# Routing the two choices of a column of tokens in separate steps among the experts' tiles

### Which function is being tuned?

```
x = x + ga * attention(layernorm(x) * (1 + ca) + sa)          # x: 8 x 512 x 128
h = layernorm(x) * (1 + cb) + sb
logits = h @ router_w.T                                       # 8 experts
topk_values, topk_indices = top_k(logits, 2)
weights = softmax(topk_values)
expert_out[e] = gelu(h @ w1[e].T + b1[e]) @ w2[e].T + b2[e]   # 128 -> 512 -> 128
x = x + gb * sum over the 2 choices of weights * expert_out[choice]
```

### Which lines change?

The sixteen routes among the tiles are issued one at a time. Before, a pair (both choices of a column) followed the scatters of tiles 2, 5, 14 and 17 for the seventh batch, and those of tiles 26, 27, 29 and 31 for the eighth. After, a single route follows each of the scatters of tiles 2, 4, 6, ..., 16 and each of those of tiles 26, 27, 28, ..., 33. Their number, their data and their order are the same.

```diff
-        def route(eng, b, t):
+        def route(eng, b, t, choices=(0, 1)):
 
             p = b % 2
             eng.wait_ge(slot_own, START + slot_ops(b + 1))
-            for k in range(2):
+            for k in choices:
                 eng.indirect_dma_start(h_sorted, bass.IndirectOffsetOnAxis(ap=slot[p][:, k, t:t + 1], axis=0),
                                        hs[p][:, t, :], None).then_inc(routed[p], 16)
...
-        ROUTE_SEVENTH_AT = {2: 0, 5: 1, 14: 2, 17: 3}
-        ROUTE_LAST_AT = {26: 0, 27: 1, 29: 2, 31: 3}
+        ROUTE_SEVENTH_AT = {2 + 2 * n: (n // 2, n % 2) for n in range(2 * T)}
+        ROUTE_LAST_AT = {26 + n: (n // 2, n % 2) for n in range(2 * T)}
...
                     if t in ROUTE_SEVENTH_AT:
-                        route(eng, LAST - 1, ROUTE_SEVENTH_AT[t])
+                        rows_of, choice = ROUTE_SEVENTH_AT[t]
+                        route(eng, LAST - 1, rows_of, (choice,))
                     if t in ROUTE_LAST_AT:
-                        route(eng, LAST, ROUTE_LAST_AT[t])
+                        rows_of, choice = ROUTE_LAST_AT[t]
+                        route(eng, LAST, rows_of, (choice,))
```

### Where does the old version spend its time?

The page is one execution under the profiler, slowest core; times in us unless marked ns, Lnnn a source line. Parts: engine busy times, 40 slices in busy tenths (PEclk is TensorE's granted clock), DMA queues, the critical chain, the costliest instruction groups (busy, mean ns, idle before and its releaser), DMA issues.

```text
span 654.1 us, 18924 instructions
## 1 busy us (share of the span) xinstructions
PE 572.4 (88%) x6699; PEld 310.0 (47%) x6699; DVE 494.4 (76%) x1132; ACT 442.8 (68%) x776; POOL 319.2 (49%) x576
## 2 busy tenths in 40 slices
PE   3668999999999999999999999988889687899970
PEld 2222334333433433343443343332688687799970
DVE  5677999898887788788788788786658375566597
ACT  5574588878778778778778788768744362457671
POOL 2615010143466666566656656654065546454570
PEclk9888999999999999999999999997999897899995
DMA  7881400300300400400300311000232222232645
GB/s 204 309 257 60 120 11 9 90 16 8 97 15 24 105 17 20 105 16 20 104 16 23 83 37 26 23 24 25 48 83 58 62 55 74 62 84 67 190 135 165
DMA packets 49868, 48.24 MB, mean 74 GB/s; under 512 B 15616, under 2 KB 44336, under 8 KB 49056
## 3 DMA queue, kind: packets, MB, share of 16 engines
q1 hardware_dynamic: 42256, 36.27, 20.6%
q0 software_dynamic: 4320, 8.92, 4.3%
q10 hardware_dynamic: 3200, 1.84, 1.0%
HBM read 28.77 MB, written 16.53 MB: 69 GB/s over the span
## 4 chain that ended last, share of the span: by engine, by line
PE 68%; DVE 17%; ACT 5%; issue 4%; another core or an unknown queue 4%; DMA 1%; DVEq 0%; POOL 0%; SPq 0%; ACTq 0%; POOLq 0%
PE ps L1054 16%; PE ps L1095 15%; PE ps L1085 13%; DVE neg_max L1400 10%; PE ps L1174 8%; PE ps L1163 7%; ACT P L1262 1%; PE ps L1122 1%; PE ps L1137 1%; ACT parts L1318 1%; PE ps L1073 1%; PE ps L1154 1%; PE ps L469 1%; DVE Q L1468 1%
## 5 line engine op out<-in xcount | busy, mean ns | idle before, releaser
L1400 DVE TENSOR_REDUCE neg_max<-ps 128x1 f32<-128x512 f32 x512 | 320.0, 682 | 64.6 <-PE ps L1054 57.3
L1262 ACT ACTIVATE P<-ps,zero 128x1024 f32<-128x1024 f32 x256 | 272.8, 1112 | 83.4 <-PE ps L1085 79.5
L1054 PE MATMUL ps<-K,Q 128*32 128x512 bf16 x2048 | 185.2, 383 | 6.8 <-DVE neg_max L1400 4.7
L1085 PE MATMUL ps<-Q,K 128*32 128x512 bf16 x2048 | 156.3, 382 | 8.7 <-ACT P L1262 4.8
L1095 PE MATMUL ps<-P,V 128*32 128x512 f32 x1024 | 134.8, 601 | 1.6 <-ACT P L1262 1.4
L1054 PEld LDWEIGHTS ps<-K,Q 128*32 128x32 bf16 x2048 | 54.0, 95 | 126.1 <-DVE neg_max L1400 78.1
L1612 POOL DMA_INDIRECT y_rows<-P,to_now x71 | 70.7, 995 | 86.9 <-DVE P L1452 48.5
L1318 ACT ACTIVATE parts<-ps,parts 128x128 f32<-128x128 f32 x228 | 63.9, 385 | 58.1 <-PE ps L1163 25.2
L1085 PEld LDWEIGHTS ps<-Q,K 128*32 128x32 bf16 x2048 | 51.0, 97 | 75.5 <-issue 32.3
L809 POOL DMA_INDIRECT h_sorted<-diag,slot x64 | 64.4, 1006 | 28.6 <-POOL max_parts L79 13.4
L1163 PE MATMUL ps<-parts 128*128 128x128 f32 x456 | 63.3, 281 | 6.7 <-issue 5.3
(11 more groups left out here) (239 smaller groups left out, 588.7 us busy)
## 6 DMA issues: line engine op xcount, KB each, us to landing
Q<-q_parts SPq DMA_DIRECT2D x24, 384.0 KB
xs<-h_sorted SPq DMA_DIRECT2D x71, 65.0 KB
W<-w_t SPq DMA_DIRECT2D x2, 2048.0 KB, 10.7
q_parts<-parts SPq DMA_DIRECT2D x8, 384.0 KB, 4.8
Q<-y_rows SPq DMA_DIRECT2D x6, 512.0 KB
diag<-att_u SPq DMA_DIRECT2D x128, 16.0 KB
Q<-max_parts SPq DMA_DIRECT2D x96, 4.0 KB
out<-Q SPq DMA_DIRECT2D x6, 256.0 KB, 2.3
```

Source lines behind the costliest of these rows:

```text
L1054: ins = eng.matmul(ring_bank(*unit)[QUAD * q:QUAD * (q + 1), :], Q[buffer_of(g)][:, g % NG * G + j, at:at + QUAD], K[buffer_of(g)][:, 0, : ...
L1085: ins = eng.matmul(bank(2 * u + j)[QUAD * q:QUAD * (q + 1), :], K[p][:, 1, at:at + QUAD], Q[p][:, g % NG * G + 2 * u + j, :], start=True, ...
L1262: nc.scalar.activation(P[s % 2][:, 2 * u:2 * u + 2, :], bank(2 * u, 2).rearrange("p (j t) -> p j t", j=2), ACT.Exp, bias=zero[:], scale=SC ...
L1400: eng.tensor_reduce(neg_max[g % 2][:, j * T + s:j * T + s + 1], ring_bank("maximum", g, s, j), AX.X, ALU.max, negate=True).then_inc(ring_u ...
```

### What were the times without the change?

| | |
|---|---|
| time, median of 3 runs | 654.04 us (652.79 to 655.49) |
| profiled execution, its own time | 655.96 us |
| span of the profile | 654.1 us |
| busy: PE / DVE / ACT / POOL | 572.4 / 494.4 / 442.8 / 319.2 us |
| h_sorted routes (L809) | 64 indirect DMAs, 64.4 us busy on POOL |
| y_rows scatters (L1612) | 71 indirect DMAs, 70.7 us busy on POOL |
| granted TensorE clock, mean | 0.962 |

### Did it help?

About level: a run takes 0.29% less time than it did.

The changed kernel takes 652.88 us (median of 39 runs, 649.4 to 658.1) against 655.16 us before (39 runs beside it): ratio 0.9971, interval 0.9958 to 0.9984, so 0.3% or about 2 us faster. Single runs of either kernel spread over 7 to 9 us.

What follows compares the result with a forecast made beforehand. TensorE was taken to bound the tiles at about 1.9 us each away from the routes, and stops growing with rows of indirect DMAs to cost time among them. The sum was 654 - 5 + 1 = 650 us, between 640 and 661 us.

Steps and rivals of the forecast that it cites:

- The stops come from rows of indirect DMAs on GpSimd: Among the routes: ScalarE twice stands over 8 us while POOL issues seven indirect DMAs, VectorE 4.79 us behind six.
- the term of 5 us: Seventh batch's routes: rows of four to six become single routes, so half of some 10 us of stops goes, 5 us.
- For the eighth batch the row is as dense as now, no gain: Eighth batch's routes: POOL issues about as densely as before the change, so no gain was counted there.
- The last route stands two scatters later, which costs 1 us at the load of tile 41: Eighth batch: last route behind scatter 33 instead of 31, tile 41's load waits for it, a loss of 1 us.
- GpSimd issues 16 in a row for the eighth batch: Eighth batch's routes: POOL issues 16 indirect DMAs in a row, at least 20.3 us (16 x 1.27).
- the rival in which this row ends at 659 us: Eighth batch: stops follow the unbroken sixteen, tile 41's loads included; some 6 us more lost, 659 us; slower by over 0.5%: 0.32.

### Why was the prediction right in direction and wrong in size?

**The main cause of the measured outcome.** Indirect DMAs that GpSimd issues close behind each other stop or slow TensorE, VectorE and ScalarE. On average one more of them costs about as long as GpSimd takes to issue it, and the change has as many of them as before. Sixteen more routes among calm tiles, with no batch work beside them and no load that waits for them, cost 20 us in a timed run (672.43 against 652.1 us), about 1.25 us each, and GpSimd issues one every 1.27 us. Eight in pairs cost 11.6 us and eight singles 8.9 us: to part the pairs is worth only the difference, 0.3 us a route. These prices include what a lower granted clock behind the stops may cost (0.83 and 0.88 over these two stretches, 1.00 without the routes). That is why 16 routes moved apart give 2 us and not more. With the seventh batch's routes alone moved apart the kernel took 649.71 us against 652.1 us, 2.4 us less; with the eighth's alone 651.83 us, 0.3 us less and not clear of noise, as the 3 us that it gains in the stops are given back behind them, where the load of tile 41 comes no earlier.

**"The stops come from rows of indirect DMAs on GpSimd": right.** The profile shows only a releaser that it can't name. Eight tensor powers of 1.04 to 1.38 us on GpSimd among the same tiles, as dense as single routes, cost nothing (13.81 us for eight tiles, 13.85 us without them), while eight routes of half the rows cost 12.0 us.

**"The stops grow faster than in proportion with the length of a row, so that singles save half of the seventh batch's 10 us": the term of 5 us failed.** From tile 0 to 28 four traces with pairs took 73.19, 72.44, 73.14 and 73.39 us, three with the change's singles 71.60, 71.02 and 72.84 us. The means are 73.0 and 71.8 us: 1.2 us saved where 5 us were forecast. The timed run with this half alone saved 2.4 us, with an interval from 0.7 to 4.4 us, so it too stays under 5 us. Even with a route behind every third tile this stretch took 70.19 us. Two things were wrong in the term. No row gives the 10 us: before tile 28 VectorE's stops without a named releaser are 2.32 and 4.79 us before the change, and 2.33, 1.92 and 1.66 us after it, so 7.1 and 5.9 us. And single routes did not make short rows. Behind its own work for the eighth batch GpSimd is late, and its scatters and routes then follow without a pause. In the trace after the change a row there holds seven indirect DMAs, where the longest row of this stretch had six before:

```profile
504.76 1.06 POOL L1612 DMA_INDIRECT y_rows<-P,to_now  x1 [0.52 <-POOL shift L728]
...
512.59 0.96 POOL L1612 DMA_INDIRECT y_rows<-P,to_now  x1 [0.30 <-issue]
```

That longer rows stop the engines for longer is borne out. Behind rows of six, seven and eight indirect DMAs in the eighth batch's stretch one tile took 4.7 to 5.3, 6.2 to 6.9 and 8.0 us in the eight traces, and 11.4 us behind a row of ten among calm tiles. Where the change took one DMA out of each of two rows of seven, the tiles behind them fell from 6.38 to 5.01 us and from 6.86 to 5.32 us, by more than a seventh.

**"For the eighth batch the row is as dense as now, no gain": wrong, but mostly made good by another error, that of the next step.** Tiles 28 to 33 took 20.4, 20.0, 20.3 and 20.0 us in four traces with pairs, and 17.5, 17.3 and 17.0 us in three with singles, a gain of 3 us: two rows of seven had become rows of six. It agrees with the 2.7 us by which eight singles were cheaper than eight in pairs among calm tiles.

**"The last route stands two scatters later, which costs 1 us at the load of tile 41": right in kind, too small.** TensorE waits 2.9 us for that load after the change and not at all before; the stretch from tile 33 to 50 grew by 2.05 us, by 3.5 us when only the eighth batch's routes were moved apart, and by 3.7 us with the seventh's behind every third tile as well. With the last four routes in pairs, so that the last one stood behind scatter 31 again, the wait was gone, and that stretch took 32.57 us as before (32.73 us), but the stop at tile 32 grew from 5.32 to 8.00 us.

**"GpSimd issues 16 in a row for the eighth batch", and the rival in which this row ends at 659 us: it does not form.** GpSimd's scatters wait for results of the engines that its own DMAs hold up, so the row breaks off after six, with a pause of 2.47 us; a second of six and a third of five follow.

The sum, from the two traces to tile 50: 1.6 us early, 2.9 us in the late stops, less 2.05 us at the load, is 2.5 us; the runs show 2.3 us between the medians. That the two agree so well is partly luck, as two other traces with the same late schedule lost 3.5 and 3.7 us from tile 33 to 50. The forecast of 650 us was 4 us below the time before: the direction was right and the gain mis-sized by the early term. The measured 0.3% lies within 0.5%, to which the forecast gave a chance of 0.22.

**A trap in reading the traces.** Between 540 and 570 us the granted clock in the trace of before is at the lower of its two levels (1.2 GHz) for two stretches, of 6.83 and 3.41 us, the first of them after the stop from 541 to 550 us, in which TensorE was busy for 2.48 of the 6 us from 544 us on. After the change it stays at 2.4 GHz there. For tiles 28 to 33 that looks like a reason for the gain, and is not: in the two other traces with the same late schedule the mean granted clock over these tiles was 0.87 and 0.86, and they took 17.3 and 17.0 us, no more than the 17.5 us of the trace after the change. From tile 33 to 50 the clock does count: with this schedule the stretch took 34.8 us at a granted clock of 1.00, and 36.2 and 36.4 us at 0.92 and 0.93. So the trace after the change shows the loss at its smallest.

### What carries over to other kernels?

Count the indirect DMAs before you rearrange them: where GpSimd issues them without a pause, each one more cost the other engines some 1.1 to 1.5 us here, of 128 rows as of 64, and parting pairs gave back about a quarter of that at most. Look at the rows that form, and not at the order in the program: in the trace before the change rows of three scatters stand among calm tiles from 598 to 613 us, and TensorE is busy for 9.97 of the 10 us from 600 us on, while behind six and more one tile took 4.7 us and up. A price of this kind is found by adding the suspected instruction among calm work, which here gave a 20 us signal for a question that was 2 us wide in the change itself. When work is spread over more steps, look up who waits for the last of them.

### What did the runs show of the hardware that was not expected?

While GpSimd issues indirect DMAs in a row, the other engines do not wait for a semaphore only: they step slowly. The chain of waits after the change passes through SyncE's queue there (start, length, what). The row begins at 540.13 us. Its steps take 0.05 us or so at first, about 0.7 us each from 542.5 us on, and 0.05 us again 1.5 us after the row's end at 547.88 us:

```profile
540.09 0.04 issue
...
543.11 0.71 issue
...
546.09 0.70 SPq L979
546.79 0.73 issue
547.55 0.69 SPq L980
548.25 0.70 issue
...
549.40 0.05 issue
549.47 0.05 issue
```

SyncE is not alone: in a row of ten indirect DMAs, which half routes among calm tiles formed with the scatters, TensorE started single matmuls at 598.98, 599.70, 600.41 and 601.09 us, the same pace. The amount of transfers is not it: the DMA engines were busy for 0.28 of the time between 544 and 550 us of the trace before. The fetching of instructions shows nothing either: the trace of before has one packet of it in the 12 us from 540 us on, and four in the 12 calm ones from 600 us on. Which shared path slows the steps was not tried, and stays open; so does whether DMAs of GpSimd that are not indirect do the same.

The Trainium skill, "SBUF — State Buffer", section "Who interferes with whom", states, of the ports of SBUF, that "DMA never contends with a compute engine", and allows a DMA one delay, in which VectorE keeps GpSimd from writing descriptors. Here GpSimd's issue keeps its 0.95 to 1.28 us and the compute engines stop, for 20 us in all with sixteen routes added; the measurement decides on the time, and whether a port of SBUF has a part in it no run here shows. The Trainium skill, "Perfetto Trace Analysis", section "DMA Instruction — SWDGE (GPSIMD)", says that the end which the profiler gives such a DMA is that of writing its descriptors and not that of moving the data. The traces agree: the route issued from 546.63 to 547.59 us in the trace of before has its packets between 548.18 and 548.53 us.
